# Queries and keys projected four heads at a time, without the turned twin, and laid out through DRAM

**Profiler page.** One profiled execution on the slowest core, in us unless ns is written; L12 is line 12 of the kernel. 1 busy time (PEld: TensorE's weight loads), 2 busy tenths in 40 slices (PEclk: granted clock), 3 DMA queues, 4 the chain that ended last, 5 costly groups with the idle time before them and its releaser, 6 DMA issues. The chain is left out here.

```text
span 509.8 us, 7091 instructions; the slowest of 8 cores (505.3 to 509.8 us)
## 1 busy us (share of the span) xinstructions
PE 408.2 (80%) x2128; PEld 252.5 (50%) x2128; DVE 418.4 (82%) x759; ACT 347.5 (68%) x598; POOL 340.0 (67%) x203
## 2 busy tenths in 40 slices
PE   8898348777777777777777777788998988998986
PEld 5645324444444444444444444446556866556863
DVE  1747899999999999999999999955687856577843
ACT  2149458888888888888888888961565832535831
POOL 2230299999999999999999999841552324342310
PEclk9989559999999999999999999997998999997999
DMA  8601553433533435434335333001530000030000
GB/s 233 175 0 22 187 145 125 146 124 125 145 125 125 145 125 139 131 126 146 127 122 149 129 123 117 2 0 33 195 82 2 2 1 1 1 84 0 1 1 23
DMA packets 17032, 46.96 MB, mean 92 GB/s; under 512 B 2402, under 2 KB 5140, under 8 KB 16740
## 3 DMA queue, kind: packets, MB, share of 16 engines
q1 hardware_dynamic: 16532, 46.11, 29.1%
q0 software_dynamic: 176, 0.33, 0.4%
q10 hardware_dynamic: 288, 0.08, 0.1%
HBM read 44.11 MB, written 0.57 MB: 88 GB/s over the span
## 5 line engine op out<-in xcount | busy, mean ns | idle before, releaser
L1441 POOL TENSOR_TENSOR arena<-arena 128x1712 f32<-128x1712 f32 x64 | 247.9, 3875 | 30.3 <-DVE arena L1138 30.3
L1182 DVE TENSOR_TENSOR_SCAN arena<-ps,arena 128x580 f32<-128x580 f32 x128 | 181.8, 1420 | 2.4
L866 ACT ACTIVATE ps<-arena 128x1024 f32<-128x1024 f32 x128 | 143.3, 1119 | 41.1 <-DVE arena L1182 30.6
L567 PE MATMUL ps<-ident,arena 128*128 128x128 f32 x512 | 82.3, 284 | 70.0 <-DVE arena L1182 54.2
L574 PE MATMUL ps<-arena,ident 128*128 128x512 f32 x256 | 132.7, 601 | 0.7 <-ACT arena L876 0.7
L567 PEld LDWEIGHTS ps<-ident,arena 128*128 128x128 f32 x512 | 54.9, 143 | 132.4 <-DVE arena L1182 106.2
L876 ACT ACTIVATE arena<-ps,arena 128x256 f32<-128x256 f32 x256 | 105.0, 460 | 1.9 <-PE ps L567 1.9
L1173 DVE SCALAR_TENSOR_TENSOR arena<-ps,arena 128x444 f32<-128x444 f32 x128 | 76.1, 595 | 2.5 <-issue 2.5
L1492 POOL TENSOR_TENSOR arena<-arena 128x512 f32<-128x512 f32 x18 | 18.7, 1041 | 38.6 <-DVE arena L1308 38.6
L574 PEld LDWEIGHTS ps<-arena,ident 128*128 128x128 f32 x256 | 39.2, 193 | 1.4 <-ACT arena L876 1.4
L581 PEld LDWEIGHTS ps<-arena,ident 128*128 128x128 f32 x128 | 24.3, 190 | 31.4 <-issue 31.4
(11 more groups left out here) (196 smaller groups left out, 565.6 us busy)
## 6 DMA issues: line engine op xcount, KB each, us to landing
arena<-b_rows SPq DMA_DIRECT2D x64, 512.0 KB, 3.8
arena<-c_rows SPq DMA_DIRECT2D x8, 272.0 KB, 5.2
arena<-arena SPq DMA_DIRECT2D x4, 512.0 KB, 5.6
first_weights<-in_k_tables SPq DMA_DIRECT2D x1, 1280.0 KB
arena<-in_k_tables SPq DMA_DIRECT2D x1, 1280.0 KB
first_weights<-in_ffn_wqkv SPq DMA_DIRECT2D x1, 768.0 KB
arena<-in_ffn_wqkv SPq DMA_DIRECT2D x1, 768.0 KB
xT<-in_x SPq DMA_DIRECT2D x2, 256.0 KB, 4.1
```

What stands on the lines that cost most here:

```text
L567: mm = pe.transpose(bank[:, b * DI + m * P:b * DI + (m + 1) * P], hst[G % STATES][:, m, tokens], ident[:])
L866: act.activation(decay(m), steps[:, m, :], ACT.Exp, scale=A[:, m, G:G + 1]).then_inc(s["da_ok"], 1)
L1182: dve.tensor_tensor_scan(hst[G % STATES][:, m, :], decay(m)[:, WARM:], dBu[G % 3][:, m, WARM:], start[:, G % 2, m:m + 1], ALU.mult, ALU.ad ...
L1441: pool.tensor_tensor(dBu[G % 3][:, :, EARLY:], du[:, :, EARLY:], row, ALU.mult).then_inc(s["dbp_ok"], 1)
```

**Timings so far.**

- time, median of 3 (lowest to highest): 512.86 us (512.75 to 514.44)
- the profiled execution's own time: 511.55 us
- its span on the slowest core: 509.8 us
- TensorE matmul busy: 408.2 us (80%)
- VectorE busy: 418.4 us (82%)
- ScalarE busy: 347.5 us (68%)
- GpSimd busy: 340.0 us (67%)
- DMA: 46.96 MB, mean 92 GB/s
- granted TensorE clock of the cores: 0.953 to 0.970

**Reference program.**

```python
h = shift_token(x)
q, k, v = jnp.split(h @ wqkv, 3, axis=-1)
q = l2norm(q) * qs
k = l2norm(k) * ksc
q = q * cos * scale + rotate_half(q) * sin * scale      # rotate_half: (-x2, x1) of the two halves of a head
k = k * cos / scale + rotate_half(k) * sin / scale
sim = einsum('bhwid,bhwjd->bhwij', bq * 8, bk)          # per window of 64 queries, 128 keys
attn = softmax(where(mask, -big, sim))
out = einsum('bhwij,bhwjd->bhwid', attn, bv)
x = x + out @ wo
h = layernorm(shift_token(x)) @ w1 + b1
x = x + (a * gelu(g)) @ w2 + b2                         # a, g: halves of h
```

**Modification.** The weights of queries and keys are reordered on the host so that 128 columns hold the first halves of four heads and the next 128 the second halves. A step projects both (two PSUM banks), so the twin weights go; a chunk has 4 steps (keys first, then queries), a layer 8. VectorE makes the products with the cosine of both halves and, written in exchanged order, those with the sine; GpSimd adds them into `rot`. The SP queue writes `rot` to DRAM and reads it back into `kT`, or into `qbd`, which now holds plain rows per head of a pair, the other head's rows zero. The scores of a pair are two matmuls into column tiles of 64 where there was one of 128. The tables double in size (8 x 640 columns); the second layer's weights are loaded after the first layer's steps, and its tables are scaled by GpSimd (`PREPARE_AT`, windows' steps 8 to 11) where ScalarE did it between projection steps. `C_up` holds two pieces in turn. The work between the steps is put to other steps.

```diff
-BLOCKS = 2 * PAIRS
-SQUARES = 2 * PAIRS
+QUADS = PAIRS // 2
+BLOCKS = 2 * QUADS
+SQUARES = BLOCKS
...
-FFN_IN_PROJ = {0: [("norm", 1, 0)], 1: [("ag", 1, 0)], 3: [("ag", 1, 1)], 4: [("ag", 1, 2)], 6: [("w2", 1, 0)]}
-VALUES_AT = {8: (0, 1), 9: (2,), 10: (3,), 11: (4,)}
-ACT_NORM_AT = 8
-DVE_NORM_AT = {9: (0, 1), 10: (2, 3)}
-QUERY_NORMS_AT = 12
-INV_AT = {12: (0, 1), 13: (2, 3)}
-SCALED_AT = {13: (0, 1), 14: (2, 3)}
-LATE_INV_AT = {1: range(0, 4)}
-PREPARE_AT = range(11, 17)
+FFN_IN_PROJ = {0: [("norm", 1, 0), ("ag", 1, 0)], 1: [("ag", 1, 1)], 2: [("ag", 1, 2)], 3: [("w2", 1, 0)]}
+VALUES_AT = {4: (0, 1), 5: (2, 3), 6: (4,)}
+NORM_AT = 4
+DVE_NORM_AT = {5: (0, 1), 6: (2, 3)}
+QUERY_NORMS_AT = 7
+INV_AT = {7: (0, 1), 8: (2, 3)}
+SCALED_AT = {8: (0, 1, 2, 3)}
+LATE_INV_AT = {2: range(0, 4)}
+PREPARE_AT = range(8, 12)
...
+            def rotated_out(l, st):
+                n = STEPS * l + st
+                ch, j = st // BLOCKS, st % BLOCKS
+                width = CCOLS[ch][1] - CCOLS[ch][0]
+                sp.wait_ge(s["raw_ok"], n + 3)
+                sp.dma_start(rotated[l, ch, j, :, 0:width].rearrange("(p a) n -> p a n", a=2),
+                             rot[:, n % ROTS, :, 0:width]).then_inc(rot_out[n % ROTS], 16)
+            def rotated_in(l, st):
...
+                src = rotated[l, ch, j].rearrange("(a r) n -> r a n", a=2)
+                sp.wait_ge(rot_out[n % ROTS], 16 * (n // ROTS + 1))
+                if j < QUADS:
+                    sp.dma_start(kT[:, 2 * Q:2 * Q + 2, c0:c1], src[:, :, 0:c1 - c0]).then_inc(k_in[ch][Q], 16)
+                else:
+                    for h in range(2):
+                        rows = slice(h * DH, (h + 1) * DH)
+                        sp.dma_start(qbd[rows, 2 * Q:2 * Q + 2, h, q0:c1], src[rows, :, q0 - c0:c1 - c0])\
+                            .then_inc(q_in[ch][Q], 16)
             for l in range(LAYERS):
+                for st in range(STEPS):
+                    rotated_out(l, st)
+                    if st >= 2:
+                        rotated_in(l, st - 2)
...
+                for st in range(STEPS - 2, STEPS):
+                    rotated_in(l, st)
+                if l + 1 < LAYERS:
+                    for dst, src in layer_loads(l + 1):
+                        sp.dma_start(dst, src).then_inc(weights_in[l + 1], 16)
...
-                pe.matmul(ps[:, bank, 0:c1 - c0], w_qkv[l][:, col:col + P], hs[:, c0:c1], start=True, stop=True)
-                pe.matmul(ps[:, bank + 1, 0:c1 - c0], w_rot[l][:, col:col + P], hs[:, c0:c1],
-                          start=True, stop=True).then_inc(s["qk_ps"], 1)
+                for half in range(2):
+                    col = (2 * j + half) * P
+                    mm = pe.matmul(ps[:, 2 * (st % 2) + half, 0:c1 - c0], w_qkv[l][:, col:col + P], hs[:, c0:c1],
+                                   start=True, stop=True)
...
                 for hp in range(PAIRS):
-                    mm = pe.matmul(ps[:, n % 2, hp * P:(hp + 1) * P], qbd[:, hp, w + 1, :],
-                                   kT[:, hp, w * WIN:(w + 2) * WIN], start=False, stop=True, skip_group_check=True)
+                    for h in range(2):
+                        mm = pe.matmul(ps[h * DH:(h + 1) * DH, n % 2, hp * P:(hp + 1) * P],
+                                       qbd[:, hp, h, (w + 1) * WIN:(w + 2) * WIN], kT[:, hp, w * WIN:(w + 2) * WIN],
+                                       start=False, stop=True, skip_group_check=True)
...
-                act.activation(qsq[:, st % SQUARES, 0:width], ps[:, 2 * (st % 2), 0:width], ACT.Square).then_inc(s["sq_ok"], 1)
+                act.activation(qsq[:, st % SQUARES, :, 0:width], ps[:, bank:bank + 2, 0:width], ACT.Square)\
+                    .then_inc(s["sq_ok"], 1)
...
-                dve.tensor_tensor(qrot[:, st % 2, :, 0:c1 - c0], ps[:, 2 * (st % 2):2 * (st % 2) + 2, 0:c1 - c0],
-                                  tables[l][:, t:t + 2, c0:c1], ALU.mult).then_inc(s["halves_ok"], 1)
+                dve.tensor_tensor(parts[:, st % 2, 0, :, 0:c1 - c0], both, tables[l][:, j // QUADS, 0, :, c0:c1], ALU.mult)
+                dve.tensor_tensor(parts[:, st % 2, 1, ::-1, 0:c1 - c0], both, tables[l][:, j // QUADS, 1, :, c0:c1],
+                                  ALU.mult).then_inc(s["halves_ok"], 1)
...
-                dve.tensor_tensor(qbd[rows, j, q0 // WIN:c1 // WIN, WIN:],
-                                  qcos[rows, st % 2, q0 - c0:c1 - c0].rearrange(win, i=WIN),
-                                  qsin[rows, st % 2, q0 - c0:c1 - c0].rearrange(win, i=WIN), ALU.add).then_inc(s["q_ok"], 1)
...
+                pool.tensor_tensor(rot[:, n % ROTS, :, 0:width], parts[:, st % 2, 0, :, 0:width],
+                                   parts[:, st % 2, 1, :, 0:width], ALU.add).then_inc(s["raw_ok"], 1)
```

More of the change, by code:

```diff
@@ L273, in layer_weights @@
         def layer_weights(take):
-            return {"qkv": take(3 * INNER), "rot": take(2 * INNER), "o": take(PAIRS * D), "1": take(2 * HID),
-                    "2": take(FB * D), "tables": take(4 * AW)}
+            return {"qkv": take(3 * INNER), "o": take(PAIRS * D), "1": take(2 * HID),
+                    "2": take(FB * D), "tables": take(8 * AW)}
         used[0] = 0
-        first_weights = sb("first_weights", [P, 3 * INNER + 2 * INNER + PAIRS * D + 2 * HID + FB * D + 4 * AW])
+        first_weights = sb("first_weights", [P, 3 * INNER + PAIRS * D + 2 * HID + FB * D + 8 * AW])
         taken = [0]
@@ L285, in adaln_block @@
         weights = [layer_weights(take_first), layer_weights(carve)]
-        w_qkv, w_rot, w_1 = ([w[k] for w in weights] for k in ("qkv", "rot", "1"))
+        w_qkv, w_1 = ([w[k] for w in weights] for k in ("qkv", "1"))
         w_o = [w["o"].rearrange("p (a n) -> p a n", a=PAIRS) for w in weights]
         w_2 = [w["2"].rearrange("p (a n) -> p a n", a=FB) for w in weights]
-        tables = [w["tables"].rearrange("p (a n) -> p a n", a=4) for w in weights]
+        tables = [w["tables"].rearrange("p (k t a n) -> p k t a n", k=2, t=2, a=2) for w in weights]
         hs = carve(AW)
@@ L327, in adaln_block @@
         c_in = [sem(f"c_in{k}") for k in range(C_PIECES)]
+        rot_out = [sem(f"rot_out{k}") for k in range(ROTS)]
+        k_in = [[sem(f"k_in{ch}{Q}") for Q in range(QUADS)] for ch in range(NC2)]
+        q_in = [[sem(f"q_in{ch}{Q}") for Q in range(QUADS)] for ch in range(NC2)]
         mod_loads = [(wmod_s, wmod), (ident[:], k_ident)]
@@ L340, in layer_loads @@
             full = (FB - 1) * P
-            return [(w_qkv[l], wqkv[l]), (tables[l], k_tables),
+            return [(w_qkv[l], wqkv[l]), (weights[l]["tables"], k_tables),
                     (w_o[l], wo[l].rearrange("(a p) n -> p a n", p=P)), (w_1[l], w1[l]),
@@ L347, in adaln_block, with scaled_tables @@
         weights_in, weights_ok = [s["w0_in"], s["w1_in"]], [s["w0_ok"], s["w1_ok"]]
-        def head_halves(w):
-            return w[:, 0:2 * INNER].rearrange("p (h a d) -> p h a d", a=2, d=DH // 2)
+        def scaled_tables(l, part):
+            return tables[l][:, part // 2, :, part % 2, :]
         def table(act, name):
@@ L636, in values, with norms @@
                           start=True, stop=True).then_inc(s["v_ps"], 1)
[L638 to L642, removed]
+            def norms(l, ch):
+                pe.wait_ge(s["sq_ok"], STEPS * l + (ch + 1) * BLOCKS + 2)
                 width = CCOLS[ch][1] - CCOLS[ch][0]
[L644 to L647, removed]
+                for half in range(2):
+                    for j in range(BLOCKS):
+                        mm = pe.matmul(ps[j * GRP:(j + 1) * GRP, 4 + ch, 0:width], heads[:],
+                                       qsq[:, j, half, 0:width], start=(half == 0), stop=(half == 1),
+                                       skip_group_check=True)
                 mm.then_inc(s["ss_ps"], 1)
@@ L665, in inverse @@
                 pe.wait_ge(s["norm_min"], NC2 * l + ch + 1)
-                rows = slice(hp * GRP, (hp + 1) * GRP)
+                rows = slice(hp // 2 * GRP, (hp // 2 + 1) * GRP)
                 if f > 1:
@@ L769, in _ @@
                         values(l, t)
-                    if st and st % PAIRS == 0:
-                        norms(l, st - 1)
+                    if st == NORM_AT:
+                        norms(l, 0)
+                    if st == STEPS:
+                        norms(l, 1)
                     if st == QUERY_NORMS_AT:
@@ L1368, in _ @@
                     if st < STEPS:
-                        halves(l, st)
-                    if 0 < (st - 1) % BLOCKS + 1 <= PAIRS and st:
-                        second_head(l, st - 1)
+                        products(l, st)
                     for k in DVE_NORM_AT.get(st, ()):
@@ L1420, in _, with prepare @@
                 layer_norm(q)
[L1424 to L1431 removed]
+            def prepare(l, part):
+                if part == 0:
+                    pool.wait_ge(weights_in[l], 16 * N_LOADS)
```

(37 more changed lines are left out.)

128 lines of the change are left out of this document (52 added, 76 removed).

**Outcome.** Slower: a run takes 4.4% more time than it did.

The changed kernel took 536.88 us (median of 4, 532.91 to 537.73) against 513.65 us: the ratio is 1.0436, 95% interval 1.0385 to 1.0487, so about 22 us slower. In some executions of any of these kernels several cores run at a lower clock and take a few per cent longer; ratios, and the column "typical core" further down, leave those executions out.

A forecast was written before the change was run, and what follows sets the result against it. TensorE was taken to set the pace in each layer's projection stage. Savings of 8.5 us, less 1.8 for tiled scores and 2 for tables, gave -4.7, so 508.1 us, range 502.5 to 513.5.

The forecast's parts named there:

- Each projection stage gets shorter, by 5 us in the first layer: First layer's projections: half as many steps save 3 us on the first columns and 2 us on the second.
- TensorE stays the limit of the second half of the columns: Projection stage, second columns: TensorE still sets the pace, with the values and norms packed into half the steps.
- The second layer gains 3.5 us, the feed-forward chain mostly unchanged: Second layer's projections: 1.5 and 2 us saved; its second columns wait for the first layer's mostly unchanged feed-forward chain.
- The copies through DRAM are hidden; they were the strongest way to the other side: DRAM round trips: hidden; if late for keys or queries, 4 us per layer, with tiled scores wholly visible, 518 us.
- The tiled scores cost 3.6 us of TensorE, half of it visible: Windows' scores as 64-column tiles: 3.6 us more TensorE work over both layers, perhaps half visible, 1.8 us in the sum.
- The tables cost 2 us ahead of the variance root: GpSimd scaling second-layer tables beside the last windows: 2.4 us per 1280 elements delays the root feed-forward needs, 2 us later.

The follow-up runs named there:

- The last kernel: Changed kernel with norm matmuls first, heavier idle work, later up-projection, tables on ScalarE, GpSimd's adds in two: 516.37 us once, otherwise 533.91 to 536.77 us.

**Why the prediction was wrong.**

The forecast was 4.7 us faster; measured were 22 us slower (ratio 1.0436), a span of 529.5 us on a typical core (the median of the eight) against 507.8 to 508.6. The main cause is in the projection stages: with half the projections TensorE ran dry in waits (3.85 us for the norm chain in the first layer, 3.02 us ahead of the first up-projection, and 3.6 and 5.8 us of VectorE's time for buffers in the two layers), and the matmuls behind those waits ran at half the clock. With the first chunk's norm matmuls put ahead of the fifth projection step and with idle work for TensorE in the waits, the typical core took 516.3 us, 13.2 less. With more idle work, the up-projection a step later, the second layer's tables scaled by ScalarE and GpSimd's adds in two, it took 508.6 us in the one execution in which every core's mean clock was 0.953 or more.

**Each projection stage gets shorter, by 5 us in the first layer.** It was put at 3 us for the first chunk of columns and 2 for the second. The first part came: on core 3, from the first product to the second chunk's first projection, the first chunk took 4.7 us instead of 8.7. The second did not: from there to the first row maximum it took 23.8 us instead of 19.6. In all the stage went from 28.8 to 28.2 us on core 4. With the clock and the waits mended it took 23.3 us, so the 5 us can be had.

**TensorE stays the limit of the second half of the columns.** This is the step that failed: it was said without a look at what TensorE waits for. Four steps do not leave the distances that eight did:
- ScalarE squares both halves into four buffers and now has to wait for the norm matmuls of the chunk before it can start the next; these stood behind a projection and two value matmuls. VectorE idled 3.6 us there in the first layer and 5.8 in the second (core 3). With the norm matmuls ahead of that projection it idled 1.85 instead of 3.79 us in the first layer (core 4), and the typical core gained 7.9 us.
- The norm chain on VectorE ends too late for TensorE, which had nothing else and idled 3.85 us. Of the chain, about 2.2 us were VectorE standing still: two steps took 1.53 and 1.51 us beside GpSimd's adds of 640 columns, against about 0.5 and 0.3 without one. With the adds in two pieces they took 0.87 and 0.84, and the hole was 2.50 us.

**Nothing was said of the clock.** It was a term put at nothing. The profile before had the hint on core 3, in a stretch behind two idle stretches of TensorE, of 1.42 and 0.89 us at the start of the windows:

```profile
388.00:394.00 6.00, 5.11 (x25) 4.01 (x22) 4.68 (x13) 2.46 (x7) 1.70 (x2) 0.73 0.00 1
```

There the clock read 0.73. In the changed kernel it read 0.50 from 376 to 382 us, 0.54 from 394 to 400 and 0.58 from 436 to 442. With matmuls of no use put in the waits, and nothing shortened, the typical core gained 4.8 us. In one and the same run, the same 16 norm matmuls took 1.29 us on a core whose clock held and 2.36 on one whose clock fell. The page "TensorE: Matmul & The Clock Gate" of the Trainium skill (section "What's actually happening") says that the array's clock is 1.2 or 2.4 GHz by how busy it has been recently; by that rule, the trace agrees, 2.36 over 1.29 being 1.8. So the hole of 3.85 us is only part of the loss, and what stands behind it the other part.

**The second layer gains 3.5 us, the feed-forward chain mostly unchanged.** Its projection stage grew from 33.4 to 40.1 us (core 4): the same waits, and the up-projections at half speed, since the first of them was put ahead of the second projection and TensorE waited 3.02 us for its input. With waits and clock mended it took 29.8 us, 3.6 less than before, so this gain too can be had.

**The copies through DRAM are hidden; they were the strongest way to the other side.** Hidden they were: the kernel with all the edits named above keeps every one of them and took 507.6 us on core 4, 505.4 before. The danger named was not the one that came.

**The tiled scores cost 3.6 us of TensorE, half of it visible.** Put alone into the kernel before, they took 22.2 us of busy time instead of 21.1, a third of what was reckoned, yet made the kernel 3.7 us slower, twice the 1.8 forecast (5.0 us on a typical core): a window went from 2.27 to 2.55 us, not for the scores' own 0.04 us (16 instructions in 1.09 against 8 in 1.05) but as the starts of the groups before and behind them moved apart. Why they do is not shown.

**The tables cost 2 us ahead of the variance root.** The multiply was sized right (2.32 us for 2.4), and the stretch from the last window of the first layer to the second layer's first product grew by 2.7 to 5.5 us, 3.7 in the mean of the cores. The mechanism was half of it: with the multiplies behind the root the stretch did not shrink, since a copy on VectorE then took 2.35 us instead of 0.32. With the tables on ScalarE it fell from 23.0 to 21.6 us on core 4, against 20.2 before.

**Open:** why two cores fell to a granted clock of 0.81, which lengthened the last stage from 30.6 us on core 4 to 34.6 on core 3. Also how the loss divides exactly between waits and clock: the idle work alone held the clock over the hole only, and the clock fell after it. The last kernel has one execution at 516.37 us and three at 533.9 to 536.8 us, so in practice its edits do not make the change worth having, and its time has no interval.

**What to carry to other kernels.**

Halving the work of the busiest engine can move the limit to whatever chain was hidden behind it, as here, where a projection stage with half the projections took 28.2 us instead of 28.8: for each long wait in the new order, ask what else that engine can do meanwhile, above all for TensorE, where the matmuls behind a hole can take twice as long (the norm matmuls 2.36 us instead of 1.29). When steps are merged, the buffers between engines and the distance from producer to consumer must be counted anew in time, not in steps. And a longer GpSimd instruction lengthened the wait of VectorE's copies and two-input steps on SBUF beside it (1.53 us beside an add of 640 columns, 0.87 beside one of 320).

**What the runs showed of the hardware.**

- TensorE made a kernel faster by doing useless work: matmuls whose result is overwritten, about 1 us each in places where it would have idled, took 5 us off (ratio 1.0337 instead of 1.0436).
- Some VectorE instructions with all their data in SBUF (a step with two inputs, a scaling, a copy) waited for GpSimd's running instruction to end: 1.53 us beside an add of 1.54, 2.35 us beside multiplies of 2.32, 0.87 with the add halved. Products with one input in PSUM were not lengthened (0.81 to 0.83 us with or without), and neither was a row sum on SBUF (0.68 us, begun 0.5 us into an add of 1.04). The page "SBUF — State Buffer" of the Trainium skill (section "🔬 SBUF: two separate sides") calls the port pair that the two engines share an exclusive lock, held for the whole instruction and not shared as bandwidth; the trace agrees, as the wait halved with the instruction.
- Two matmuls in different column tiles of 64 ran almost in the time of one of 128 (1.09 against 1.05 us for a window's four pairs), but with them a window took 2.55 us instead of 2.27.
- On cores 2 and 3 the changed kernel showed a granted clock of at most 0.81 from about 440 us on, between the two levels seen elsewhere, while cores 0 and 1 showed 1.00 from 502 us on; what brings it on was not tested.
